# Attention layer of a four-layer GNN kernel: greatest logits, attended rows, bias and tanh of a chunk kept in PSUM in place of SBUF

## The chip, the cores and the metric

The kernel runs on one NeuronCore of a Trainium2 chip (trn2). The metric is the device time of one execution in microseconds; the median of the runs is given. Lower is better.

## What is computed

The reference is four graph layers over 3125 nodes with 96 features and 53125 directed edges (two copies of 25000 and one self loop for each node). Each layer takes the layer-normed, clipped node features and adds its result to them. The layers are a three-step graph convolution, an edge-message layer, the attention layer (the one that the diff touches) and a mean-aggregation layer. The attention layer, cut to what matters:

```python
h = x @ W
a_src, a_dst = h @ att_src, h @ att_dst
e = leaky_relu(a_src[src] + a_dst[dst], 0.2)
m = segment_max(e, dst)
e = exp(e - m[dst])
denom = segment_sum(e, dst)
alpha = e / (denom[dst] + 1e-16)
out = segment_sum(h[src] * alpha[:, None], dst)
return tanh(out + bias)
```

## The kernel before, in words

The 3125 nodes are 25 blocks of P = 125, one node to a partition. A table CT (fp16) holds for each pair of source and target node how many edges join them: partition = source lane, then 25 source blocks, then the 3125 targets. The sparse layers are thus dense products with that table.

The attention layer works on chunks k of targets (DST): first one of 125 nodes, then six of 500. For each chunk it passes over the 25 source blocks i, so there are 175 steps j = (k, i), in the order of STEPS. What one step does, by engine:

- ScalarE, magnitudes (L1765): att = |dst row + a_src|, SBUF to SBUF, up to two steps ahead.
- GpSimd (L596): att += the linear dst row, 125 x 500 fp32, all three operands in SBUF. This is GpSimd's only work in the stage, and it does it 175 times.
- ScalarE, exponent (L1773): exp of it, from SBUF into one of three PSUM banks.
- VectorE, weights (L1146): min(exp, bound) times the counts, PSUM and SBUF to SBUF.
- TensorE (L1569): the product with the source block's rows HS, accumulated in PSUM over the 25 steps of a chunk. There are six att buffers in the ring (SLOTS).

VectorE also finds the greatest key of each target's sources, 33 steps ahead of the weights (B + LEAD): greatest (L1121, L1125) takes counts from SBUF and `side` in PSUM and writes `side` again. For the last 33 steps nothing of that is left to do. So VectorE's order is: greatest(j + 33), weights(j), greatest(j + 34), weights(j + 1), and so on. Three pieces are put between these, once for each chunk, and they are what the change touches:

- dst_terms(k + 1), at step i = 18 of chunk k (L1134 to L1138): reduces the transposed maxima (PSA, in PSUM) to `top`, one number per node, and makes of it the greatest logit, and of that the column dst_lin. L1135, L1136, L1137 and L1138 work on 125 x 4 elements (four blocks of a chunk).
- normalized(k − 1), at step i = 10 of chunk k (L1153 to L1157): the attended sums of a chunk, transposed by TensorE into outT (PSUM), divided by their weights (L1155), plus the bias row (L1157). The result is OX, in SBUF.
- add_attention(k − 1), at step i = 14 (L1163): X += OX, after ScalarE's tanh of OX (L1785, tanh_of, at step i = 13 in ScalarE's order).

Each VectorE instruction of these chains waits for the one before it (link).

TensorE's pieces around them: transposed_max(k + 1) behind the matmuls of step 16 (L1536), dst_terms_rows(k + 1) behind those of step 18 (L1540, 16 small matmuls that spread dst_abs and dst_lin over the lanes into the banks abs_row and lin_row), out_transposed(k − 1) behind step 6 (L1555). outT is a view of the bank abs_row, so TensorE writes that bank for both purposes. ScalarE copies the two rows to SBUF (rows_to_sbuf, L1757) before step 23 of a chunk and the attended sums (out_to_sbuf, L1780) at step 7.

The order on every engine is written out by hand, with semaphores between the engines.

Of the kernel before, what the change touches and what calls it, by code (L numbers as in the profile page):

```python
# [17 lines left out]
ALU = mybir.AluOpType  # L18
# [4 lines left out]
N, E, D, DE = 3125, 53125, 96, 4  # L23
P = 125
# [18 lines left out]
DST = PB[-1:] + PB[:-1]  # L43
# [17 lines left out]
NEG_SLOPE, SOFTMAX_EPS = 0.2, 1e-16  # L61
# [8 lines left out]
def build_program(nc, x, dst_tiles, src_tiles, dst_lanes, dst_runs, src_runs, src_last_steps, edge_attr_T, weights_T,  # L70
# [3 lines left out]
    with ctx:  # L74
# [3 lines left out]
        def sem(name):  # L78
            return ctx.enter_context(nc.semaphore(name))
# [31 lines left out]
        X = sb("X", [P, B, D], fp32)  # L111
# [6 lines left out]
        ROWS = ROWS_all[0:P, :, :]  # L118
# [3 lines left out]
        lnm = sb("lnm", [P, B], fp32)  # L122
# [10 lines left out]
        take = carver(CT_words[:, NWORDS - SETUP:NWORDS])  # L133
# [11 lines left out]
        take = carver(AR)  # L145
# [21 lines left out]
        def hot(s):  # L167
# [4 lines left out]
        take = carver(AR)  # L172
# [20 lines left out]
        take = carver(CT_words[:, LENT * NPAD // 2:])  # L193
# [12 lines left out]
        take = carver(AR)  # L206
# [1 line left out]
        acc = take(P, 500)  # L208
        att = take(P, SLOTS * 500).rearrange("p (s n) -> p s n", s=SLOTS)
        dst_rows = take(P, 4 * 500).rearrange("p (s r n) -> p s r n", s=2, r=2)  # L210
        OX = take(P, 4 * D).rearrange("p (c d) -> p c d", c=4)
        outF = take(D + 1, 500)
        a_src_abs, a_src_lin, a_src_key = take(P, B), take(P, B), take(P, B)
        ends = take(P, 2)
# [40 lines left out]

        PSO = [PS[0:D + 1, 512 * k:512 * k + 512] for k in range(2)]
        EXPS = [PS[0:P, 512 * k:512 * k + 512] for k in range(2, 5)]
        side = PS[0:P, 2560:3072]
        lin_row, abs_row = PS[0:P, 3072:3584], PS[0:P, 3584:4096]
        PSA = lin_row.rearrange("p (c n) -> p c n", c=4)  # L260
        outT = abs_row.rearrange("p (c n) -> p c n", c=4)

        att_w = sem("att_w")
        ends_ready, ends_psum = sem("ends_ready"), sem("ends_psum")
# [1 line left out]
            sem("att_cols"), sem("max_step"), sem("acc_T"), sem("terms_ready"), sem("row_psum"), sem("row_sbuf"))  # L266
        abs_done, att_added, exp_done, w_done, att_psum = (
            sem("abs_done"), sem("att_added"), sem("exp_done"), sem("w_done"), sem("att_psum"))
        out_sbuf, out_T, out_read = sem("out_sbuf"), sem("out_T"), sem("out_read")
        ox_ready, tanh_done = sem("ox_ready"), sem("tanh_done")  # L270
        d_zero = [sem(f"d_zero{k}") for k in range(5)]
        zeros_set = sem("zeros_set")
# [27 lines left out]
        def reach(eng, s, v):  # L300

            if not isinstance(v, int) or v > 0:
                eng.wait_ge(s, v)
# [302 lines left out]
        def _(dve):  # L606
            chain = [0]

            def link(ins):
                chain[0] += 1  # L610
                ins.then_inc(dve_chain, 1)
                dve.wait_ge(dve_chain, chain[0])
# [99 lines left out]
            def over_blocks(v, nb=B):  # L712
                return v.unsqueeze(2).to_broadcast([P, nb, D])

            def over_nodes(v, nb=B):
                return v.to_broadcast([P, nb, D])
# [411 lines left out]
            def dst_terms(k):  # L1128

                n0, nn = DST[k]  # L1130
                nc_, bl = nn // P, slice(n0 // P, (n0 + nn) // P)
                top = cmax[:, bl]
                dve.wait_ge(acc_T, k + 1)
                link(dve.tensor_reduce(top, PSA[:, 0:nc_, 0:P], AX.X, ALU.max))  # L1134
                link(dve.tensor_scalar(top, top, 0.5, span, ALU.subtract, ALU.mult))  # L1135
                link(dve.scalar_tensor_tensor(top, top, ends[:, 1:2], a_dst[:, bl], ALU.subtract, ALU.add))  # L1136
                link(dve.scalar_tensor_tensor(top, top, NEG_SLOPE, top, ALU.mult, ALU.max))  # L1137
                dve.scalar_tensor_tensor(dst_lin[:, bl], a_dst[:, bl], 0.5 + 0.5 * NEG_SLOPE, top, ALU.mult, ALU.subtract  # L1138
                                         ).then_inc(terms_ready, 1)

# [8 lines left out]
            def normalized(k):  # L1149

                nc_ = DST[k][1] // P
                dve.wait_ge(out_T, k + 1)
                link(dve.tensor_scalar(lnm[:, 0:nc_], outT[:, 0:nc_, D:D + 1].rearrange("p k o -> p (k o)"), SOFTMAX_EPS, None, ALU.add))  # L1153
                link(dve.reciprocal(lnm[:, 0:nc_], lnm[:, 0:nc_]))
                dve.tensor_tensor(OX[:, 0:nc_, :], outT[:, 0:nc_, 0:D], over_blocks(lnm[:, 0:nc_], nc_), ALU.mult).then_inc(out_read, 1)  # L1155
                dve.wait_ge(out_read, k + 1)
                dve.tensor_tensor(OX[:, 0:nc_, :], OX[:, 0:nc_, :], over_nodes(ROWS[:, 2:3, :], nc_), ALU.add).then_inc(ox_ready, 1)  # L1157

            def add_attention(k):
                n0, nn = DST[k]  # L1160
                bl = slice(n0 // P, (n0 + nn) // P)
                dve.wait_ge(tanh_done, k + 1)
                link(dve.tensor_tensor(X[:, bl, :], X[:, bl, :], OX[:, 0:nn // P, :], ALU.add))  # L1163

            for j in range(B):
                greatest(j)
# [77 lines left out]
        def _(pe):  # L1244
# [296 lines left out]

            def dst_terms_rows(k):
                n0, nn = DST[k]
                reach(pe, out_read, k - 1)
                pe.wait_ge(terms_ready, k + 1)
                for row, col in ((abs_row, dst_abs), (lin_row, dst_lin)):
                    for c in range(nn // P):
                        last = over_lanes(row[:, c * P:(c + 1) * P], col[:, n0 // P + c:n0 // P + c + 1])
                    last.then_inc(row_psum, 1)
# [37 lines left out]
        def _(act):  # L1587
# [193 lines left out]

            def tanh_of(k):
                act.wait_ge(ox_ready, k + 1)
                ox = OX[:, 0:DST[k][1] // P, :]
                act.activation(ox, ox, ACT.Tanh).then_inc(tanh_done, 1)  # L1785

            act.wait_ge(att_cols, 1)
# [60 lines left out]
```

## Time and profile before

| What | Value |
|---|---|
| median of 3 runs | 1704.28 us (1700.93 to 1705.10) |
| profiled execution: its own time | 1699.38 us |
| profiled execution: its span | 1697.5 us |
| mean granted TensorE clock | 0.877 |
| busy: TensorE | 1344.4 us (79%) |
| busy: VectorE | 1262.2 us (74%) |
| busy: GpSimd | 843.4 us (50%) |
| busy: ScalarE | 758.8 us (45%) |
| chain that ended last, by engine | VectorE 33%, TensorE 26%, GpSimd 18%, issue 11% |

The profiled execution is one run under the hardware profiler; its time lies below the three timed runs. The span is from its first to its last recorded instruction. Busy shares are means over stages with different limits. The attention stage runs from about 1310 to 1578 us of the span. In the rows below PE is TensorE's matmul, DVE VectorE, ACT ScalarE, POOL GpSimd; L1157 is line 1157 of the kernel. In an instruction's operands "arena" is the SBUF region from which most work buffers are carved, OX, cmax, att and acc among them, "PS" is PSUM, "counts_T" the count table and "dinv" the SBUF tensor that holds a_dst in this layer.

### The profile page before, as it was taken

Reading aid. Unit: us, or ns where it says so; the run is one execution under the profiler, and the core shown is the slowest. Engines: PE = TensorE matmul, PEld = TensorE weight load, DVE = VectorE, ACT = ScalarE, POOL = GpSimd, SP = SyncE. Lnnn points to the kernel's source line nnn. Section 1 sums busy time; section 2 is a strip of 40 time slices with the busy share of each in tenths; the row PEclk is TensorE's granted clock in tenths of the full one; section 3 lists DMA queues with packets and bytes.
Section 4 is the critical chain, followed back from the end, with each engine's and each line's share of the span. In section 5 each row is a group of like instructions: output and inputs, shape, how many; then the busy total and the mean of one; then the engine's idle time right before and its main releaser. Section 6 shows DMA issues by size and latency. Waiting matters only on the chain.

```text
span 1697.5 us, 25005 instructions
## 1 busy us (share of the span) xinstructions
PE 1344.4 (79%) x6709; PEld 838.4 (49%) x6709; DVE 1262.2 (74%) x3813; ACT 758.8 (45%) x1398; POOL 843.4 (50%) x658
## 2 busy tenths in 40 slices
PE   5566675798989966899999999999622578888594
PEld 4233333455555555566777767677422322222352
DVE  8899999614140263689999899897678999996636
ACT  0599887453534421233333333233101679899110
POOL 2832333000000048888878788888652478888001
PEclk9888879999999975899999999999556589899797
DMA  3011111262323025344444444444423000000001
GB/s 52 14 48 45 46 43 57 84 173 92 110 74 107 23 55 117 95 126 123 115 122 127 126 120 124 118 121 126 93 58 75 0 1 1 1 0 1 3 1 29
DMA packets 108713, 120.69 MB, mean 71 GB/s; under 512 B 58116, under 2 KB 100834, under 8 KB 108635
## 3 DMA queue, kind: packets, MB, share of 16 engines
q1 hardware_dynamic: 75291, 89.60, 18.4%
q0 software_dynamic: 33344, 30.15, 7.5%
q8 instruction: 36, 0.59, 0.1%
q14 instruction: 42, 0.34, 0.1%
HBM read 66.74 MB, written 52.47 MB: 70 GB/s over the span
## 4 chain that ended last, share of the span: by engine, by line
DVE 33%; PE 26%; POOL 18%; issue 11%; DMA 7%; ACT 5%; DVEq 0%; ACTq 0%; SPq 0%; POOLq 0%
POOL arena L567 17%; PE PS L1342 12%; DVE arena L689 7%; DVE arena L688 5%; DMA arena<-src_part,counts_T 4%; DVE PS L1125 4%; DVE arena L1146 3%; DMA arena<-dst_runs,row_of 2%; PE PS L1380 2%; PE PS L1320 2%; PE PS L1331 2%; ACT arena L1765 2%; PE PS L1386 1%; DVE arena L986 1%; ACT PS L1773 1%
## 5 line engine op out<-in xcount | busy, mean ns | idle before, releaser
L567 POOL DMA_INDIRECT arena<-src_part,counts_T x345 | 437.3, 1268 | 105.2 <-issue 94.5
L1290 PE MATMUL PS<-arena 125*125 125x500 f16 x588 | 168.5, 448 | 97.6 <-DVE arena L689 75.0
L596 POOL TENSOR_TENSOR arena<-arena 125x500 f32<-125x500 f32 (+1 forms) x175 | 196.3, 1153 | 91.3 <-ACT arena L1765 90.4
L1342 PE MATMUL PS<-counts_T,arena 125*96 125x500 f16 (+1 forms) x1050 | 213.3, 359 | 6.7 <-DVE arena L793 6.7
L1569 PE MATMUL PS<-arena 125*97 125x500 f32 (+1 forms) x350 | 179.0, 617 | 41.2 <-DVE arena L1146 34.5
L689 DVE TENSOR_SCALAR arena<-arena 125x500 f16<-125x500 int16 x588 | 203.4, 346 | 0.0
L528 POOL DMA_INDIRECT arena<-dst_runs,row_of x50 | 107.4, 2147 | 160.4 <-ACT arena L1634 148.9
L1735 ACT ACTIVATE arena<-arena 125x480 f32<-125x480 f32 x85 | 51.3, 604 | 301.1 <-DVE arena L1010 301.0
L1290 PEld LDWEIGHTS PS<-arena 125*125 125x125 bf16 x588 | 93.2, 161 | 172.9 <-issue 148.1
L1342 PEld LDWEIGHTS PS<-counts_T,arena 125*96 125x96 f16 x1050 | 118.7, 125 | 103.8 <-issue 31.2
L1498 PE MATMUL PS<-arena,counts_T 125*96 125x500 f16 x380 | 151.4, 398 | 19.9 <-DVE arena L962 19.2
L688 DVE TENSOR_SCALAR arena<-arena 125x125 bf16<-125x125 int16 x588 | 153.6, 261 | 9.5 <-PE PS L1290 9.4
L825 DVE TENSOR_TENSOR arena<-PS,arena 125x384 f32<-125x384 f32 (+1 forms) x21 | 10.8, 515 | 191.0 <-PE PS L1353 190.9
L542 POOL TENSOR_TENSOR arena<-X,lnm 125x480 f32<-125x480 f32 x5 | 4.9, 987 | 291.9 <-DVE lnm L859 291.9
L1499 PE MATMUL PS<-arena,counts_T 125*96 125x500 f16 x380 | 147.6, 388 | 0.0
L986 DVE SCALAR_TENSOR_TENSOR arena<-arena 125x96 f32<-125x96 f32 x424 | 133.7, 315 | 1.0 <-ACT arena L1735 0.7
L972 DVE SCALAR_TENSOR_TENSOR arena<-arena 125x96 f32<-125x96 f32 x424 | 133.5, 315 | 0.1
L1471 PEld LDWEIGHTS PS<-W,counts_T 96*125 96x125 f32 x850 | 110.3, 195 | 38.9 <-issue 35.3
L1569 PEld LDWEIGHTS PS<-arena 125*97 125x97 f32 x350 | 52.5, 186 | 154.4 <-DVE arena L1146 136.3
L962 DVE TENSOR_SCALAR arena<-counts_T,node_id 125x500 f16<-125x500 int16 x380 | 121.5, 383 | 2.4
L1765 ACT ACTIVATE arena<-arena 125x500 f32<-125x500 f32 (+1 forms) x175 | 115.1, 659 | 14.7 <-PE PS L1569 14.5
L1146 DVE SCALAR_TENSOR_TENSOR arena<-PS,counts_T 125x500 f32<-125x500 f32 (+1 forms) x175 | 107.1, 615 | 18.7 <-ACT PS L1773 18.2
(344 smaller groups left out, 2596.1 us busy)
## 6 DMA issues: line engine op xcount, KB each, us to landing
dst_part_at_first_edge<-zeros SPq DMA_DIRECT2D x120, 170.0 KB, 2.0
arena<-dst_part_at_first_edge SPq DMA_DIRECT2D x85, 240.0 KB, 2.9
running_sums<-arena SPq DMA_DIRECT2D x85, 240.0 KB, 3.1
arena<-src_part,counts_T POOLq DMA_INDIRECT x345
counts_T<-src_last_steps SPq DMA_DIRECT2D x21, 250.0 KB, 3.7
lent_counts<-counts_T SPq DMA_DIRECT2D x6, 732.4 KB
counts_T<-lent_counts SPq DMA_DIRECT2D x6, 732.4 KB
X<-x SPq DMA_DIRECT2D x2, 1125.0 KB
```

The costliest lines, as they stand in the source:

```text
L567: pool.indirect_dma_start(out=Z[:, slot, k, :], out_offset=None, in_=P_dram, in_offset=bass.IndirectOffsetOnAxis(ap=src_idx[:, i * G + k:i ...
L596: pool.tensor_tensor(v, v, dst_rows[:, k % 2, 0, 0:nn], ALU.add).then_inc(att_added, 1)
L688: dve.tensor_scalar(onehotL[:, r, :], iota_w[:, 0:P], keyL[:, s:s + 1], None, ALU.is_equal)
L689: dve.tensor_scalar(onehotR[r], iota_w[:, :], keyR[:, s:s + 1], None, ALU.is_equal).then_inc(onehots, 1)
L986: dve.scalar_tensor_tensor(SO[:, slot, k, :], prev, same[:, bass.ds(i * G + k, 1)], y, ALU.mult, ALU.add).then_inc(s_step, 1)
L1146: dve.scalar_tensor_tensor(att[:, j % SLOTS, 0:nn], EXPS[j % ESLOTS][:, 0:nn], WEIGHT_BOUND, CT[:, i, n0:n0 + nn], ALU.min, ALU.mult).then ...
L1290: pe.matmul(PS[0:P, bass.ds(regs[j], B * W)], onehotL[:, hot(s), :], onehotR[hot(s)], start=False, stop=True, skip_group_check=True).then_ ...
L1342: last = pe.matmul(PS[0:D, 512 * (k % 2):512 * (k % 2) + nn], SPL[:, s, b, :] if isinstance(b, int) else SPL[:, s, bass.ds(b, 1), :].rearr ...
L1498: pe.matmul(gathered, PH[:, 0, b, :], src_hot[hot_slot(q, b)], start=b == 0, stop=False)
L1499: pe.matmul(gathered, PH[:, 1, b, :], src_hot[hot_slot(q, b)], start=False, stop=b == B - 1).then_inc(src_hots_used, 1)
L1569: pe.matmul(PSO[k % 2][:, 0:nn], HS[:, i, :], att[:, j % SLOTS, 0:nn], start=i == 0, stop=i == B - 1).then_inc(att_psum, 1)
L1765: act.activation(att[:, j % SLOTS, 0:nn], dst_rows[:, k % 2, 1, 0:nn], ACT.Abs, bias=a_src_abs[:, i:i + 1]).then_inc(abs_done, 1)
```

## The change

`top`, the working value of dst_terms, goes to four PSUM columns (`tops`) in the bank of `side`. The logit is written to cmax in SBUF, and the leaky-relu result of it to `top`. OX is gone: normalized divides the attended sums in place in outT and adds the bias there, ScalarE takes the tanh in place there, and add_attention adds from there to X. TensorE may overwrite that bank with the next rows only when X has been added to: its wait in dst_terms_rows is on the new semaphore x_added in place of out_read.

```diff
-        OX = take(P, 4 * D).rearrange("p (c d) -> p c d", c=4)
...
-        side = PS[0:P, 2560:3072]
+        side, tops = PS[0:P, 2560:3060], PS[0:P, 3064:3068]
...
+        attended = outT[:, :, 0:D]
...
-                top = cmax[:, bl]
+                top, logit = tops[:, 0:nc_], cmax[:, bl]
                 dve.wait_ge(acc_T, k + 1)
                 link(dve.tensor_reduce(top, PSA[:, 0:nc_, 0:P], AX.X, ALU.max))
                 link(dve.tensor_scalar(top, top, 0.5, span, ALU.subtract, ALU.mult))
-                link(dve.scalar_tensor_tensor(top, top, ends[:, 1:2], a_dst[:, bl], ALU.subtract, ALU.add))
-                link(dve.scalar_tensor_tensor(top, top, NEG_SLOPE, top, ALU.mult, ALU.max))
+                link(dve.scalar_tensor_tensor(logit, top, ends[:, 1:2], a_dst[:, bl], ALU.subtract, ALU.add))
+                link(dve.scalar_tensor_tensor(top, logit, NEG_SLOPE, logit, ALU.mult, ALU.max))
...
-                dve.tensor_tensor(OX[:, 0:nc_, :], outT[:, 0:nc_, 0:D], over_blocks(lnm[:, 0:nc_], nc_), ALU.mult).then_inc(out_read, 1)
-                dve.wait_ge(out_read, k + 1)
-                dve.tensor_tensor(OX[:, 0:nc_, :], OX[:, 0:nc_, :], over_nodes(ROWS[:, 2:3, :], nc_), ALU.add).then_inc(ox_ready, 1)
+                ox = attended[:, 0:nc_, :]
+                link(dve.tensor_tensor(ox, ox, over_blocks(lnm[:, 0:nc_], nc_), ALU.mult))
+                dve.tensor_tensor(ox, ox, over_nodes(ROWS[:, 2:3, :], nc_), ALU.add).then_inc(ox_ready, 1)
...
-                link(dve.tensor_tensor(X[:, bl, :], X[:, bl, :], OX[:, 0:nn // P, :], ALU.add))
+                dve.tensor_tensor(X[:, bl, :], attended[:, 0:nn // P, :], X[:, bl, :], ALU.add).then_inc(x_added, 1)
+                dve.wait_ge(x_added, k + 1)
...
-                reach(pe, out_read, k - 1)
+                reach(pe, x_added, k - 1)
...
-                ox = OX[:, 0:DST[k][1] // P, :]
+                ox = attended[:, 0:DST[k][1] // P, :]
```

No instruction changes its place; what changes is where operands lie. On VectorE, dst_terms of a chunk of 500, which stands behind the weights of step 18 (before with -, changed with +; the names left of <- are written, those right of it read, pointer scalars included):

```order
-L1134 TENSOR_REDUCE arena<-PS 125x4
-L1135 TENSOR_SCALAR arena<-arena 125x4
-L1136 SCALAR_TENSOR_TENSOR arena<-arena,dinv 125x4
-L1137 SCALAR_TENSOR_TENSOR arena<-arena 125x4
-L1138 SCALAR_TENSOR_TENSOR arena<-dinv,arena 125x4
+L1134 TENSOR_REDUCE PS<-PS 125x4
+L1135 TENSOR_SCALAR PS<-PS,arena 125x4
+L1136 SCALAR_TENSOR_TENSOR arena<-PS,arena,dinv 125x4
+L1137 SCALAR_TENSOR_TENSOR PS<-arena 125x4
+L1138 SCALAR_TENSOR_TENSOR arena<-dinv,PS 125x4
```

L1134, L1135 and L1137 now write PSUM, L1135, L1136 and L1138 read it; L1137 still reads its tensor (twice) from SBUF.

On VectorE, normalized and add_attention of a chunk of 500, with the semaphores they wait for, before:

```order
L1154 RECIPROCAL lnm<-lnm 125x4 [waits dve_chain]
L1155 TENSOR_TENSOR arena<-PS,lnm 125x384 [waits dve_chain]
L1157 TENSOR_TENSOR arena<-arena,node_row_params 125x384 [waits out_read]
...
L1163 TENSOR_TENSOR X<-X,arena 125x384 [waits tanh_done]
```

and changed (the division is now on line 1156, since the file has one line more ahead of it):

```order
L1154 RECIPROCAL lnm<-lnm 125x4 [waits dve_chain]
L1156 TENSOR_TENSOR PS<-PS,lnm 125x4x96 [waits dve_chain]
L1157 TENSOR_TENSOR PS<-PS,node_row_params 125x4x96 [waits dve_chain]
...
L1163 TENSOR_TENSOR X<-PS,X 125x384 [waits tanh_done]
```

All three keep their places and sizes and have one SBUF tensor among their inputs in place of one or two.

## Rows read from the trace of the kernel before

**Rows 1.** Busy time by stretch: start:end, length, then us and instructions of each engine, clock.

```profile
1387.00:1393.00 6.00, 6.00 (x20) 3.88 (x19) 4.66 (x9) 3.35 (x6) 0.64 (x1) 0.60 0.01 1
...
1408.00:1445.00 37.00, 30.62 (x76) 10.07 (x76) 36.23 (x63) 34.05 (x58) 32.51 (x27) 0.95 0.00 1
...
1541.00:1578.00 37.00, 29.80 (x64) 7.90 (x62) 21.65 (x37) 32.26 (x55) 30.05 (x25) 1.00 0.00 1
```

**Rows 2.** What VectorE waited for, 1340 to 1541 us: us, times, longest.

```profile
DVE arena L1146 <- ACT PS L1773: 6.4, 5, 2.0
DVE arena L1134 <- PE PS L1536: 1.4, 3, 0.5
```

**Rows 3.** VectorE's timeline, second and third chunk: start us, us, instruction.

```profile
1367.42 3.57 DVE L1157 TENSOR_TENSOR arena<-arena,node_row_params 125x96 f32<-125x96 f32 x1
...
1382.11 1.20 DVE L1135 TENSOR_SCALAR arena<-arena 125x4 f32<-125x4 f32 x1
1383.35 1.16 DVE L1136 SCALAR_TENSOR_TENSOR arena<-arena,dinv 125x4 f32<-125x4 f32 x1
1384.54 1.16 DVE L1137 SCALAR_TENSOR_TENSOR arena<-arena 125x4 f32<-125x4 f32 x1
```

**Rows 4.** VectorE's timeline where GpSimd is idle, before and behind its additions.

```profile
1321.34 0.21 DVE L1135 TENSOR_SCALAR arena<-arena 125x1 f32<-125x1 f32 x1
...
1576.44 0.56 DVE L1157 TENSOR_TENSOR arena<-arena,node_row_params 125x384 f32<-125x384 f32 x1
```

**Rows 5.** GpSimd's timeline (in brackets: idle before it, and what ended that).

```profile
1369.62 1.25 POOL L596 TENSOR_TENSOR arena<-arena 125x500 f32<-125x500 f32 x1
...
1371.98 1.24 POOL L596 TENSOR_TENSOR arena<-arena 125x500 f32<-125x500 f32 x1 [1.11 <-ACT arena L1765]
...
1383.24 1.25 POOL L596 TENSOR_TENSOR arena<-arena 125x500 f32<-125x500 f32 x1
...
1384.45 1.24 POOL L596 TENSOR_TENSOR arena<-arena 125x500 f32<-125x500 f32 x1
```

**Rows 6.** VectorE's groups by form, 1340 to 1580 us: busy us, mean ns, idle before.

```profile
L1135 DVE TENSOR_SCALAR arena<-arena 125x4 f32<-125x4 f32 x6 | 3.8, 631 | 0.2
L1136 DVE SCALAR_TENSOR_TENSOR arena<-arena,dinv 125x4 f32<-125x4 f32 x6 | 4.4, 728 | 0.2
L1137 DVE SCALAR_TENSOR_TENSOR arena<-arena 125x4 f32<-125x4 f32 x6 | 4.0, 664 | 0.2
L1155 DVE TENSOR_TENSOR arena<-PS,lnm 125x384 f32<-125x384 f32 x6 | 3.4, 559 | 0.2
L1155 DVE TENSOR_TENSOR arena<-PS,lnm 125x96 f32<-125x96 f32 x1 | 0.3, 258 | 0.0
L1157 DVE TENSOR_TENSOR arena<-arena,node_row_params 125x384 f32<-125x384 f32 x6 | 4.8, 800 | 0.2
L1157 DVE TENSOR_TENSOR arena<-arena,node_row_params 125x96 f32<-125x96 f32 x1 | 3.6, 3571 | 0.0
L1163 DVE TENSOR_TENSOR X<-X,arena 125x384 f32<-125x384 f32 x6 | 6.0, 1008 | 0.6 <-ACT arena L1785 0.6
L1163 DVE TENSOR_TENSOR X<-X,arena 125x96 f32<-125x96 f32 x1 | 0.6, 611 | 0.0
```

**Rows 7.** Two lines by source, whole trace: count, duration ns least/median/greatest, first and last start.

```profile
L1125 DVE SCALAR_TENSOR_TENSOR PS<-counts_T,arena,PS x161: 351/730/744, 1311.1 to 1527.8; 125x500 f32<-125x500 f16 x138, 125x125 f32<-125x125 f16 x23
...
L1146 DVE SCALAR_TENSOR_TENSOR arena<-PS,counts_T x175: 273/669/682, 1329.0 to 1572.2; 125x500 f32<-125x500 f32 x150, 125x125 f32<-125x125 f32 x25
```

**Rows 8.** Timeline of TensorE and VectorE around the rows of a chunk, and in the last.

```profile
1386.05 3.69 PE L1540 MATMUL PS<-ident,arena 125*125 125x125 f32 x16 [3.42 <-DVE arena L1138]
...
1392.82 0.68 DVE L1146 SCALAR_TENSOR_TENSOR arena<-PS,counts_T 125x500 f32<-125x500 f32 x1 [1.34 <-ACT PS L1773]
...
1424.06 1.98 PE L1540 MATMUL PS<-ident,arena 125*125 125x125 f32 x16
...
1544.28 0.68 DVE L1146 SCALAR_TENSOR_TENSOR arena<-PS,counts_T 125x500 f32<-125x500 f32 x1 [0.52 <-ACT PS L1773]
```

More of the change, by code:

```diff
@@ L268, in build_program @@
             sem("abs_done"), sem("att_added"), sem("exp_done"), sem("w_done"), sem("att_psum"))
-        out_sbuf, out_T, out_read = sem("out_sbuf"), sem("out_T"), sem("out_read")
+        out_sbuf, out_T, x_added = sem("out_sbuf"), sem("out_T"), sem("x_added")
         ox_ready, tanh_done = sem("ox_ready"), sem("tanh_done")
```

## The prediction

> **What bounds the kernel now.** I read the page first: VectorE is the largest single engine on the chain that ended last, and two of its lines there, L1125 and L1146, belong to the attention stage, the only stage the diff touches. Next the stretches of that stage [rows 1]. In a typical tile of 500 nodes (1408 to 1445 us) VectorE is busy 36.23 of 37.00 us, ScalarE 34.05, GpSimd 32.51, TensorE 30.62; in the last tile (1541 to 1578 us), where no greatest() is left, VectorE falls to 21.65 and ScalarE leads. So VectorE sets the pace until about 1540 us. Its waits say the same [rows 2]: from 1340 to 1541 us it waited 6.4 us for ScalarE's exponentials and 1.4 us for TensorE's transposes, under 4% of 201 us. A microsecond taken off VectorE before 1540 us is a microsecond of the span unless another engine takes over.
>
> Then the instructions that the change touches [rows 3]. L1135, L1136 and L1137 work on four numbers per partition, yet around 1382 us they take 1.20, 1.16 and 1.16 us; without GpSimd at work beside them the first takes 0.21 us [rows 4]. They end at 1383.31, 1384.51 and 1385.70, just behind the moments at which a GpSimd addition gives way to the next, 1383.24 and 1384.45, and the end of the last [rows 5]. L1157 at 1367.42 takes 3.57 us for 96 elements: it ends at 1370.99, when GpSimd has run out of work (its addition from 1369.62 ends at 1370.87, and the next starts at 1371.98) [rows 3, 5]. These are not computing times, they are waits for GpSimd.
>
> Which VectorE instructions suffer? In the list by form [rows 6], those with all tensor operands in SBUF vary: L1135 (means 631 ns), L1136 (728), L1137 (664), L1157 (800; once 3571), L1163 (1008; once 611). L1155, whose tensor comes from PSUM, stands at 559 ns. The two lines that run 161 and 175 times in the stage, mostly beside the same GpSimd additions, L1125 and L1146, take one tensor from SBUF and one from PSUM and never pass 744 and 682 ns [rows 7]. The Trainium skill ("SBUF — State Buffer", "Who interferes with whom") says that VectorE with at most one SBUF input, outside its 2-port modes, does not contend with GpSimd, and that with two it does; by that rule, the trace agrees. It also says there that whichever takes the shared pair first keeps it for one whole instruction and the other blocks; L1157 at 1367.42 passed over two changes of instruction, so here the row says more than the rule.
>
> **The change, part by part.** The floors are the same instructions without GpSimd: L1135 0.21 us [rows 4], L1157 and L1163 0.56 us for 384 elements [rows 4], 0.26 us for 96 elements (L1155's small form); for L1136 I take L1135's 0.21 also.
> 1. L1135 and L1136 get their tensor from PSUM (L1136 its second from SBUF, the form of L1125). Six tiles: (631 − 210) x 6 = 2.5 us and (728 − 210) x 6 = 3.1 us. Saved: 5.6.
> 2. L1157 reads PSUM and one SBUF row: (800 − 560) x 6 = 1.4, and 3.57 − 0.26 = 3.3 for the small tile. About 0.2 of it lies in the last tile, where ScalarE paces and hides it. Saved: 4.5.
> 3. L1163 reads PSUM and X: (1008 − 560) x 6 = 2.7, and 0.61 − 0.26 = 0.35. Saved: 3.0.
> 4. L1137 keeps both tensor inputs in SBUF (logit twice) and is now the one instruction of the stage that can still wait so. Today its waits are (664 − 160) x 6 = 3.0 us. When it comes at a random moment of a GpSimd addition of 1.2 us (spacing of [rows 5]), it waits 0.6 on average, 3.6 in all. Added: 0.6. Ends: −3.0 (no wait) and +16.8 (each as long as the worst wait seen, 3.3). I take 0.6, since all but one of the waits in [rows 3, 6] fit one addition or less.
> 5. Five VectorE instructions a tile now write PSUM. The nearest pair is L1125 (to PSUM, 730 ns median) and L1146 (to SBUF, 669 ns) [rows 7], which also differ in input type: 0 to 0.06 us each, 30 to 35 of them, 0 to 2 us, and nothing shows a gain. Taken: +0.8. The Trainium skill ("VectorE: DVE Perf Modes", "The TRN2 errata") gives PSUM-source VectorE instructions 62 more cycles at 0.96 GHz than SBUF-source ones, an estimate of 0.065 us each, so some 2 us for the same 30: a rule against this change. The trace does not bear it out: L1155 from PSUM and L1157 from SBUF both take 0.56 us [rows 4, 6].
> 6. Follow-on. In the tile of 1382 us TensorE stood 3.42 us while VectorE was held, the granted clock was 0.60 in 1387 to 1393 us (most of it at 1.2 GHz, the lower level) [rows 1], the 16 small matmuls of dst_terms_rows took 3.69 us, and VectorE then waited 1.34 us for ScalarE; the same 16 took 1.98 us at 1424 us, where VectorE had been held shortly [rows 8]. Rows like the one with 1.34 us occur twice in the stage. I take half: −1.3. Ends: 0 and −2.7.
> 7. At no cost: TensorE's wait on x_added in place of out_read. In order, it is followed by weights of later steps, which VectorE issues after add_attention (i = 14 against i = 18), so it is met when TensorE arrives. If it were late, dst_terms_rows and all matmuls behind it would stand, and with them ScalarE's rows_to_sbuf. The wait on x_added on VectorE replaces one of the same kind. ScalarE's tanh from and to PSUM (0.52 us before) may move by a tenth; in front of it ScalarE has slack until 1540 us, and only the last one is on the end path. No DMA or GpSimd instruction changes.
>
> Sum: −5.6 −4.5 −3.0 +0.6 +0.8 −1.3 = **−13.0 us**. Does it arrive? The next engine is ScalarE. In the last tile, where it paces, a step of VectorE is 0.52 us of waiting and 0.68 of work, 1.20 in all [rows 8], so 25 steps are 30.1 us, plus two row copies, outF and tanh at 0.5 each, 32.1 us a tile. VectorE's tile of some 36 us [rows 1] falls by some 2.2 to 34: still the pace. The last dst_terms (1532 us) is latency for all that follows, so its share counts too. Against the profiled execution's 1699.38 us that gives 1686.4. The median shown, 1704.28, lies 4.9 above that execution, and the three runs spread over 4.2 us; a level between them less 13.0 is 1689 to 1691. I say **1690.5**.
>
> **The rivals.**
> - *L1137 inherits the waits.* The instructions ahead no longer align with GpSimd, GpSimd is denser, and each L1137 waits a whole addition, 1.2 us: 7.2 instead of 3.0, and no clock gain. Saved 13.1 − 4.2 − 0.8 = 8.1: 1695. For it: the mean of 664 ns is three rows of 1.17 and three of 0.16, so half of them wait a whole addition already. Against: the other half do not. 0.14.
> - *The time turns into waits on TensorE and ScalarE.* At the lower clock TensorE takes nearly twice as long (3.69 against 1.98 us for the same 16 matmuls [rows 8]), and its 30.62 us a tile [rows 1] then exceed the 34 us of VectorE; if such spells bite more once VectorE is faster, so that the waits of [rows 2] grow by half the saving, 6.5 stay: 1697. Against: today these waits are 7.8 us in 201. 0.12.
> - *The placement does nothing for the four-number instructions* (they also take a pointer scalar from SBUF, which may be what waits). Then term 1 falls away: 7.4 saved, 1696. Against: L1125 has such a scalar and never waits. 0.04.
> - *Slower.* L1137 is passed over as L1157 was, until GpSimd runs dry. GpSimd can run some four additions ahead (six att buffers), so up to 4.8 us, six times 28.8 instead of 3.0. The others' gain of 12.3 is eaten when a wait reaches 2.55 us; at 4.8 the kernel is 13.5 slower: 1717. For it: one row in over twenty. 0.04.
>
> **How the numbers follow.** 0.3% is 5.1 us and about what a measurement of this kernel tells from no change, so faster means under 1699.2. Forecast 0.66. Of it and the first three rivals nearly all lies under 1699.2, but the second and third, started from the lower level of the runs or halved again, can stay within: faster 0.88, same 0.08, slower 0.04. The range runs from 1684.5 (term 4 at −3.0, term 6 at −2.7, low runs) to 1698.5, which takes in the first rival and most of the second.
>
> **What would show it.** After the change: L1135 and L1136 at 0.15 to 0.25 us and L1156, L1157, L1163 at 0.56 to 0.62 with hardly any spread; L1137 alone spread, up to 1.2; the stage from the first L1153 to the last some 12 us shorter, VectorE still at 96% until its last greatest(). Wrong would be: L1137 over 2 us, L1135 or L1163 still over 1 us, or VectorE's wait for ScalarE's exponentials risen from 6.4 to over 12 us before the last tile.

## The result

| | kernel before | changed kernel |
|---|---|---|
| median, first comparison | 1703.7 us (1700.93 to 1705.1, 4 runs) | 1683.49 us (1678.41 to 1686.74, 4 runs) |
| profiled execution, its own time | 1699.38 us | 1683.89 us |
| span | 1697.5 us | 1682.0 us |
| attention stage: first weights (L1146) to the subtraction behind the last add_attention (L1183, now L1184) | 1328.98 to 1578.18: 249.2 us | 1329.79 to 1562.57: 232.8 us |
| behind the stage, to the end of the span | 119.3 us | 119.4 us |

The ratio is 0.9887, 95% interval 0.9864 to 0.9910: faster, by 15 to 23 us. The forecast was 1690.5 us with a range down to 1684.5; the time lies 1 us under the range. Three more comparisons of the same changed kernel, told below, gave 0.9917, 0.9910 and 0.9904. The direction and the place were right. How much the change is worth, and why the measured time fell outside the range, needed the runs below.

The touched instructions in the changed kernel, grouped by form on VectorE, 1340 to 1565 us (busy us, mean ns, idle before); they answer to [rows 6]:

```profile
L1137 DVE SCALAR_TENSOR_TENSOR PS<-arena 125x4 f32<-125x4 f32 x6 | 4.6, 772 | 0.2
L1156 DVE TENSOR_TENSOR PS<-PS,lnm 125x384 f32<-125x384 f32 x6 | 3.4, 566 | 0.2
L1157 DVE TENSOR_TENSOR PS<-PS,node_row_params 125x384 f32<-125x384 f32 x6 | 3.4, 566 | 0.2
L1163 DVE TENSOR_TENSOR X<-PS,X 125x384 f32<-125x384 f32 x6 | 3.3, 547 | 0.5 <-ACT PS L1786 0.5
L1135 DVE TENSOR_SCALAR PS<-PS,arena 125x4 f32<-125x4 f32 x6 | 1.4, 230 | 0.2
L1136 DVE SCALAR_TENSOR_TENSOR arena<-PS,arena,dinv 125x4 f32<-125x4 f32 x6 | 1.3, 222 | 0.2
...
L1157 DVE TENSOR_TENSOR PS<-PS,node_row_params 125x96 f32<-125x96 f32 x1 | 0.3, 266 | 0.0
```

L1135 fell from 631 to 230 ns, L1136 from 728 to 222, L1157 from 800 (and 3571 once) to 566 (and 266), L1163 from 1008 to 547. L1137, which still reads its tensor twice from SBUF, rose from 664 to 772. The same kernel by source (count, least/median/greatest ns) shows who still has spread:

```profile
L1137 DVE SCALAR_TENSOR_TENSOR PS<-arena x7: 167/242/2762, 1322.6 to 1520.2; 125x4 f32<-125x4 f32 x6, 125x1 f32<-125x1 f32 x1
...
L1163 DVE TENSOR_TENSOR X<-PS,X x7: 244/545/557, 1373.0 to 1562.0; 125x384 f32<-125x384 f32 x6, 125x96 f32<-125x96 f32 x1
```

VectorE's waits in it from 1335 to 1526 us (us, times, longest), against 6.4 and 1.4 in [rows 2]:

```profile
DVE arena L1146 <- ACT PS L1774: 4.2, 4, 2.0
DVE PS L1134 <- PE PS L1537: 0.4, 1, 0.4
```

Two chunks by stretch (length, then busy us of TensorE, its weight loads, VectorE, ScalarE and GpSimd, clock), which answer to [rows 1]:

```profile
1403.00:1438.00 35.00, 30.41 (x76) 9.84 (x76) 34.72 (x62) 33.84 (x58) 31.89 (x27) 0.95 0.00 1
...
1473.00:1508.00 35.00, 28.70 (x75) 8.97 (x75) 34.76 (x60) 32.50 (x55) 30.38 (x26) 1.00 0.00 0
```

VectorE is still the busiest engine of a chunk, 34.7 of 35 us. ScalarE did not take over.

The one large wait that is left, on VectorE's and on GpSimd's timeline (start, length):

```profile
1379.43 2.76 DVE L1137 SCALAR_TENSOR_TENSOR PS<-arena 125x4 f32<-125x4 f32 x1
```

```profile
1378.50 3.67 POOL L596 TENSOR_TENSOR arena<-arena 125x500 f32<-125x500 f32 x3
```

The additions follow one another without a pause until 1382.17 (the line shows the last three), and L1137 ends at 1382.19, when GpSimd has nothing left. It was passed over at two changes from one addition to the next, as L1157 at 1367.42 was in [rows 3, 5]. L1137 over 2 us is one of the signs of being wrong that the prediction named; it came in one of six chunks.

### The profile page after: what moved, and what is told of

It is laid out like the page before. It is cut to its first block, busy times and chain, and to the rows that moved or that the text cites. A ratio compares the mean times of both kernels' runs of the same rounds, so it can differ in the third digit from the quotient of the medians.

```text
span 1682.0 us, 25005 instructions
## 1 busy us (share of the span) xinstructions
PE 1339.6 (80%) x6709; PEld 835.3 (50%) x6709; DVE 1246.7 (74%) x3813; ACT 758.9 (45%) x1398; POOL 837.8 (50%) x658
## 4 chain that ended last, share of the span: by engine, by line
DVE 34%; PE 26%; POOL 17%; issue 11%; DMA 7%; ACT 4%; DVEq 0%; ACTq 0%; SPq 0%; POOLq 0%
POOL arena L567 16%; PE PS L1343 12%; DVE arena L689 7%; DVE arena L688 5%; DVE PS L1125 5%; DMA arena<-src_part,counts_T 5%; DVE arena L1146 4%; DMA arena<-dst_runs,row_of 2%; PE PS L1381 2%; PE PS L1321 2%; PE PS L1332 2%; DVE arena L986 1%; ACT arena L1766 1%; PE PS L1387 1%; PE PS L1354 1%
## 5 line engine op out<-in xcount | busy, mean ns | idle before, releaser
L1499 PE MATMUL PS<-arena,counts_T 125*96 125x500 f16 x380 | 151.3, 398 | 18.9 <-DVE arena L962 18.8
L1146 DVE SCALAR_TENSOR_TENSOR arena<-PS,counts_T 125x500 f32<-125x500 f32 (+1 forms) x175 | 107.3, 616 | 16.2 <-ACT PS L1774 16.0
```

The source lines that it names most:

```text
L1146: dve.scalar_tensor_tensor(att[:, j % SLOTS, 0:nn], EXPS[j % ESLOTS][:, 0:nn], WEIGHT_BOUND, CT[:, i, n0:n0 + nn], ALU.min, ALU.mult).then ...
L1499: pe.matmul(gathered, PH[:, 0, b, :], src_hot[hot_slot(q, b)], start=b == 0, stop=False)
```

## The experiments

The runs below change or repeat one of the two kernels, each with its expectation as it was written before the run. In all of them "lock wait" is my word for the time by which a touched VectorE instruction exceeds its length without GpSimd (L1135 0.23, L1136 0.22, L1137 and L1138 0.16, L1157 and L1163 0.56 for 384 elements and 0.26 for 96), summed over a profile's stage from its timeline. "Other waits" are VectorE's waits for ScalarE and TensorE in the stage, up to its last microsecond. Ratios are to the kernel before on the same chip; stage and waits come from one profiled execution of each kernel, the medians from all its executions.

| kernel | stage us | lock wait us | other waits us | median us | ratio (95%) |
|---|---|---|---|---|---|
| before | 249.2 | 16.5 | 22.1 | 1703.7 | |
| before_again | 250.3 | 16.7 | 22.6 | 1700.45 | 0.9995 (0.9984 to 1.0006) |
| attended_only | 245.4 | 12.4 | 22.4 | 1697.53 | 0.9974 (0.9964 to 0.9984) |
| tops_only | 237.2 | 8.8 | 18.4 | 1691.88 | 0.9945 (0.9932 to 0.9958) |
| changed kernel | 232.8 | 3.6 | 19.2 | 1683.49 | 0.9887 (0.9864 to 0.9910) |
| after_again | 235.6 | 5.5 | 19.8 | 1687.16 | 0.9917 (0.9904 to 0.9931) |
| after_third | 235.0 | 5.3 | 19.4 | 1687.40 | 0.9910 (0.9891 to 0.9930) |
| after_fourth | 234.2 | 5.0 | 18.9 | 1685.40 | 0.9904 (0.9882 to 0.9926) |
| logit_twice | 230.0 | 0 | 18.6 | 1685.48 | 0.9896 (0.9874 to 0.9917) |
| logit_twice_again | 230.2 | 0 | 18.4 | 1679.63 | 0.9873 (0.9856 to 0.9891) |
| reduce_four_times | 247.3 | 1.6 | 21.9 | 1702.92 | 0.9995 (0.9981 to 1.0008) |
| before_short_add | 228.1 | 0 | 18.4 | 1679.33 | 0.9871 (0.9844 to 0.9897) |
| after_short_add | 228.4 | 0 | 18.6 | 1679.08 | 0.9865 (0.9838 to 0.9891) |
| scale_from_sbuf | 230.0 | 0 | 18.6 | 1682.43 (one run) | |

### How steady are the two kernels?

before_again and after_again are the two kernels unchanged.

> The kernel before, unchanged, against itself: the floor of the comparison. Ratio 1.000 within 0.3%. Open question: the profiled execution of before (1699.4 us) lay 4.3 us under the median of its runs, that of the changed kernel at its median. If the level of a run simply wanders, this profile shows the attention stage (first weights at L1146 to the subtraction at L1183) at 249 us within 1 us wherever the total lands, and the difference between totals sits elsewhere. If the stage itself wanders (other phase between VectorE and GpSimd, other waits), it shows 245 to 255 us, with L1135, L1136, L1137, L1157 and L1163 of other lengths.

> The changed kernel, unchanged, timed in more rounds. Theory A (the change is worth what its profile's stage shows, 249.2 less 232.8 = 16.4 us): ratio 0.990. Theory B (the profiled execution of before was a lucky one, the typical gain is 20 us or more because typical waits of before are longer than those I counted): ratio 0.988 or less. L1137 again the only line with spread.

Measured: the stage of before wanders by 1 us (249.2 and 250.3), that of the changed kernel by 3 (232.8 to 235.6). Inside it the waits change place. In before_again, VectorE by form, 1340 to 1590 us:

```profile
L1136 DVE SCALAR_TENSOR_TENSOR arena<-arena,dinv 125x4 f32<-125x4 f32 x6 | 6.2, 1041 | 0.2
L1137 DVE SCALAR_TENSOR_TENSOR arena<-arena 125x4 f32<-125x4 f32 x6 | 6.0, 998 | 0.2
L1163 DVE TENSOR_TENSOR X<-X,arena 125x384 f32<-125x384 f32 x6 | 5.7, 954 | 0.6 <-ACT arena L1785 0.6
L1157 DVE TENSOR_TENSOR arena<-arena,node_row_params 125x384 f32<-125x384 f32 x6 | 4.5, 746 | 0.2
L1135 DVE TENSOR_SCALAR arena<-arena 125x4 f32<-125x4 f32 x6 | 3.6, 606 | 0.2
L1157 DVE TENSOR_TENSOR arena<-arena,node_row_params 125x96 f32<-125x96 f32 x1 | 1.1, 1057 | 0.0
```

L1136 and L1137 wait more than in [rows 6] (1041 and 998 ns against 728 and 664), the small L1157 much less (1057 against 3571), and the sum is the same, 16.7 against 16.5 us. after_again came out at 14.1 us of gain by its ratio, nearer to theory A's 16.4 than to theory B's 20 or more, though theory A's ratio of 0.990 lies just outside the interval of 0.9904 to 0.9931. So the profiled execution of before was not a lucky one; theory B falls.

Much of the scatter of the totals lies outside the stage. A profiled execution's own time less its stage is 1450.2 and 1451.6 us for the kernel before, 1449.8 to 1453.7 for the changed kernel, and 1446 to 1458 over all the runs here, with no order by kernel. What lies behind the stage alone runs from 116.1 to 122.3 us; the near equal 119.3 and 119.4 in the first table are two draws from that.

after_third and after_fourth repeat the changed kernel beside logit_twice.

> The changed kernel once more, beside logit_twice on the same chip. Its gain was 20 us in four runs (interval 15 to 23) and 14.1 us in five (interval 12 to 16). If the true gain is near 15, this gives a ratio of 0.990 to 0.992; if the first comparison was the typical one, 0.988 to 0.989.

> The changed kernel as the neighbour of logit_twice_again on the same chip: ratio 0.990 to 0.992, stage 233 to 236 us.

Their ratios, 0.9910 and 0.9904, are gains of 15 and 16 us. The mean of the four ratios is 0.9905, 16 us; the stage means differ by 249.8 − 234.4 = 15.4 us. The first comparison, 20 us, was the highest of four draws, and it held the lowest run of all, 1678.41; of the others only one, at 1680.4, came near it.

### The two halves of the change

attended_only is the changed kernel with the edit shown here, so that only the attended rows are in PSUM. tops_only is the kernel before with those lines of the change that concern `tops`, `top` and `logit`, so that only the greatest logits are.

```diff
-                top, logit = tops[:, 0:nc_], cmax[:, bl]
+                top = logit = cmax[:, bl]
```

> Only the attended rows, bias and tanh in PSUM; the greatest logits stay in SBUF. By the sum: L1157 and L1163 at 0.57 and 0.55 us without spread (7.5 us saved), L1135, L1136, L1137 as long as before (8.6 us of waits in all). If waits are independent, ratio 0.9956 (7.5 us). If following waits shrink with each microsecond of stall removed, 9 us, ratio 0.9947. If the waits only move to the instructions that are left, under 4 us, ratio over 0.9977.

> Only the greatest logits in PSUM; OX stays in SBUF. By the sum: L1135 and L1136 at 0.22 us (5.5 us saved), L1137 waits 3 to 5 us in six tiles, L1157 and L1163 as long as before. 5 us in all, ratio 0.9971; with shorter TensorE pauses ahead of dst_terms_rows and the clock kept, 8 us, ratio 0.9953. Together with attended_only the parts should give 12.5 us by the sum, and the full change 16 to 20: if the two parts measured alone add up to clearly less than the whole, the rest comes from waits that need both stalls gone.

Measured: 4.4 us (interval 2.7 to 6.1) and 9.4 us (7.1 to 11.6), together 13.8, about the 14.1 of the whole change in the same comparison. But the shares are the reverse of my terms, 7.5 and 5.5. attended_only, VectorE by form:

```profile
L1135 DVE TENSOR_SCALAR arena<-arena 125x4 f32<-125x4 f32 x6 | 5.6, 934 | 0.2
L1136 DVE SCALAR_TENSOR_TENSOR arena<-arena,dinv 125x4 f32<-125x4 f32 x6 | 5.3, 882 | 0.2
L1137 DVE SCALAR_TENSOR_TENSOR arena<-arena 125x4 f32<-125x4 f32 x6 | 5.0, 832 | 0.2
L1157 DVE TENSOR_TENSOR PS<-PS,node_row_params 125x384 f32<-125x384 f32 x6 | 3.4, 566 | 0.2
L1163 DVE TENSOR_TENSOR X<-PS,X 125x384 f32<-125x384 f32 x6 | 3.3, 548 | 0.5 <-ACT PS L1786 0.5
```

The three small instructions wait 12.2 us here in place of the 8.5 of [rows 6] (12.4 and 16.5 of lock wait with all lines). That looks as if waits taken from one place came back in another, but before_again has the same 12.2 us on these three lines with nothing moved. One L1135, at 1379.80 us, takes 3.29 us: the long wait that L1157 had in the profiled before, on the small chunk's sums, sits one piece further on. tops_only, the same view:

```profile
L1157 DVE TENSOR_TENSOR arena<-arena,node_row_params 125x384 f32<-125x384 f32 x6 | 5.4, 899 | 0.2
L1137 DVE SCALAR_TENSOR_TENSOR PS<-arena 125x4 f32<-125x4 f32 x6 | 5.3, 879 | 0.2
L1163 DVE TENSOR_TENSOR X<-X,arena 125x384 f32<-125x384 f32 x6 | 4.0, 663 | 0.6 <-ACT arena L1785 0.6
...
L1163 DVE TENSOR_TENSOR X<-X,arena 125x96 f32<-125x96 f32 x1 | 1.2, 1183 | 0.0
L1157 DVE TENSOR_TENSOR arena<-arena,node_row_params 125x96 f32<-125x96 f32 x1 | 1.2, 1166 | 0.0
```

How the lock waits share out among the lines differs from one execution of the kernel before to the next. L1157 and L1163 have 7.8 us of them in the profiled before and 4.3 in before_again, which ran on the chip of the two halves. Against before_again attended_only removes just these 4.3, and tops_only removes the 7.2 of L1135 and L1136 and 0.7 more. So nothing here shows that a wait removed in one place comes back in another. Where L1135 is held to the end of an addition, L1136 starts just behind it and waits for nearly the whole next one, and so does L1137 [rows 3, 5]; that makes this chain the dearer place.

The other waits tell the halves apart more sharply. With attended_only they stay at 22.4 us; with tops_only they fall to 18.4, as low as without any lock wait. The stage of tops_only, 237.2 us, is 12.6 us under that of before, more than the 9.4 of its totals; the rest of that profiled execution was the longest of all, 1458 us, so by this one profile the size of the half is open by some 3 us.

### No GpSimd, no difference

Both kernels with GpSimd's addition over one column of 500; the other columns go on without the linear row.

```diff
-                pool.tensor_tensor(v, v, dst_rows[:, k % 2, 0, 0:nn], ALU.add).then_inc(att_added, 1)
+                pool.tensor_tensor(v[:, 0:1], v[:, 0:1], dst_rows[:, k % 2, 0, 0:1], ALU.add).then_inc(att_added, 1)
```

> The kernel before with GpSimd's addition of the linear row cut to one column of 500 (the other columns are left without it). Theory A (VectorE's long instructions are waits for GpSimd's long additions): L1135, L1136 and L1137 at 0.16 to 0.25 us, L1157 and L1163 at 0.56, in every tile. Theory B (they are waits for ScalarE, for a bank or for the semaphore chain): they stay at 0.5 to 3.6 us as in the kernel before.

> The changed kernel with the same cut of GpSimd's addition to one column of 500. Theory A: nothing is left for the change to remove, so its time equals that of before_short_add within 2 us. Theory B (PSUM operands are of themselves faster or slower on VectorE or ScalarE): the two differ by more than 2 us; PSUM dearer by 0.065 us an instruction would show as 2 us slower.

Measured: 1679.33 and 1679.08 us, stages 228.1 and 228.4. VectorE by form in before_short_add, operands in SBUF as in the kernel before:

```profile
L1157 DVE TENSOR_TENSOR arena<-arena,node_row_params 125x384 f32<-125x384 f32 x6 | 3.4, 560 | 0.2
L1163 DVE TENSOR_TENSOR X<-X,arena 125x384 f32<-125x384 f32 x6 | 3.3, 548 | 0.6 <-ACT arena L1785 0.6
L1135 DVE TENSOR_SCALAR arena<-arena 125x4 f32<-125x4 f32 x6 | 1.4, 229 | 0.2
L1136 DVE SCALAR_TENSOR_TENSOR arena<-arena,dinv 125x4 f32<-125x4 f32 x6 | 1.3, 223 | 0.2
L1137 DVE SCALAR_TENSOR_TENSOR arena<-arena 125x4 f32<-125x4 f32 x6 | 1.0, 162 | 0.2
```

and in after_short_add, in PSUM:

```profile
L1157 DVE TENSOR_TENSOR PS<-PS,node_row_params 125x384 f32<-125x384 f32 x6 | 3.4, 566 | 0.2
L1163 DVE TENSOR_TENSOR X<-PS,X 125x384 f32<-125x384 f32 x6 | 3.3, 547 | 0.5 <-ACT PS L1786 0.5
L1135 DVE TENSOR_SCALAR PS<-PS,arena 125x4 f32<-125x4 f32 x6 | 1.4, 229 | 0.2
L1136 DVE SCALAR_TENSOR_TENSOR arena<-PS,arena,dinv 125x4 f32<-125x4 f32 x6 | 1.3, 222 | 0.2
L1137 DVE SCALAR_TENSOR_TENSOR PS<-arena 125x4 f32<-125x4 f32 x6 | 1.0, 171 | 0.2
```

Theory A holds on both counts. With GpSimd's long additions gone every excess is gone, so the excesses were waits for them. An operand in PSUM costs 0 to 0.009 us an instruction here.

The 0.065 us that the prediction estimated from the table of the Trainium skill ("VectorE: DVE Perf Modes", "The TRN2 errata") did not appear.

The whole change is worth nothing measurable without GpSimd's long additions beside it.

### A stall of known length

From the changed kernel, the reduction of dst_terms is issued four times in place of once.

```diff
                 link(dve.tensor_reduce(top, PSA[:, 0:nc_, 0:P], AX.X, ALU.max))
+                link(dve.tensor_reduce(top, PSA[:, 0:nc_, 0:P], AX.X, ALU.max))
+                link(dve.tensor_reduce(top, PSA[:, 0:nc_, 0:P], AX.X, ALU.max))
+                link(dve.tensor_reduce(top, PSA[:, 0:nc_, 0:P], AX.X, ALU.max))
```

> From the changed kernel: the reduction at L1134 is issued four times in place of once, with the same output. That is a VectorE stall of known length, 3 x 0.71 us in six tiles and 3 x 0.33 in the small one, 13.8 us, that has nothing to do with GpSimd. Theory A (a stall of VectorE costs itself only): 13.8 us over the changed kernel. Theory B (each stall also lets TensorE idle and its clock fall, and that costs VectorE a wait for ScalarE of 1.3 us or more in a tile): 16 to 22 us over it. If VectorE had slack, less than 12.

Measured: 1702.92 us, 15.5 us over after_third on the same chip. In the stage, 18 reductions of 0.687 us with a gap of 0.03 are 12.9 us (the small chunk's 1.0 lies ahead of it), and the stage grew by 247.3 − 234.4 = 12.9. But lock waits fell by 3.3 us at the same time (L1137, now on L1140):

```profile
L1140 DVE SCALAR_TENSOR_TENSOR PS<-arena 125x4 f32<-125x4 f32 x6 | 2.6, 435 | 0.2
```

so the added stall cost more than its length: other waits rose from 19.3 to 21.9 us. On average a microsecond of stall costs about 1.3: (249.8 − 228.5) / 16.6 = 1.28 from the lock waits (228.5 is logit_twice's 230.1 less its extra instruction's 1.6), and (12.9 + 3.3 x 1.28) / 12.9 = 1.33 here. Theory B is right in kind, its size just under the range given. This rests on the profiles: by the ratios of the totals the added cost is 14.5 us, uncertain by some 4, which does not tell 13.8 from 16.

It is an average, and not a price for any stall. The halves give 4.4 us of stage for 4.2 us of lock wait removed from L1157 and L1163 (attended_only, other waits unmoved), and 12.6 for 7.8 removed, nearly all of it in dst_terms (tops_only, other waits down by 4.0), with one profile each. The surcharge lies with stalls in dst_terms, where TensorE waits for the last instruction, L1138, before it can go on to the rows and the matmuls behind them.

Where that comes from shows in the last dst_terms of three profiles. In before_again (TensorE, then VectorE; in brackets the idle time before):

```profile
1539.58 3.69 PE L1540 MATMUL PS<-ident,arena 125*125 125x125 f32 x16 [3.00 <-DVE arena L1138]
...
1546.35 0.68 DVE L1146 SCALAR_TENSOR_TENSOR arena<-PS,counts_T 125x500 f32<-125x500 f32 x1 [4.57 <-ACT PS L1773]
```

In the profiled before, the same place:

```profile
1536.44 1.98 PE L1540 MATMUL PS<-ident,arena 125*125 125x125 f32 x16 [2.79 <-DVE arena L1138]
...
1540.66 0.68 DVE L1146 SCALAR_TENSOR_TENSOR arena<-PS,counts_T 125x500 f32<-125x500 f32 x1 [2.03 <-ACT PS L1773]
```

In after_again:

```profile
1525.92 1.98 PE L1541 MATMUL PS<-ident,arena 125*125 125x125 f32 x16 [0.93 <-DVE arena L1138]
...
1530.15 0.68 DVE L1146 SCALAR_TENSOR_TENSOR arena<-PS,counts_T 125x500 f32<-125x500 f32 x1 [2.03 <-ACT PS L1774]
```

TensorE stood 3.00, 2.79 and 0.93 us. The granted clock over the 16 matmuls (before_again, before, after_again; it is the column behind GpSimd's):

```profile
1539.00:1544.00 5.00, 4.42 (x18) 3.90 (x19) 2.74 (x6) 1.86 (x3) 0.22 (x1) 0.50 0.01 2
```

```profile
1536.00:1541.00 5.00, 4.56 (x23) 3.00 (x24) 2.94 (x7) 3.49 (x6) 0.87 (x2) 1.00 0.01 2
```

```profile
1523.00:1528.00 5.00, 4.07 (x24) 2.66 (x24) 4.60 (x10) 4.78 (x10) 4.96 (x5) 1.00 0.00 0
```

At a granted clock of 0.50, the 1.2 GHz level, the 16 matmuls take 1.7 us more, and VectorE waits 4.57 us. At 1.00, 2.4 GHz, it waits 2.03 us, whether TensorE had stood 2.79 us (before) or 0.93 (after_again). So the extra wait comes with the lower clock, and a long pause of TensorE is not always followed by it. Of the five chunks from 1380 us on, these 16 matmuls took 2.7 to 3.7 us in place of 1.98 in two of before, four of before_again, four of attended_only, none of tops_only, and one, one, two and one of the changed kernel's four profiles. With reduce_four_times, where the stall has nothing to do with GpSimd, it is all five, 2.5 to 3.2 us. TensorE's pauses ahead of them were 0.9 to 1.6 us in tops_only, and 2.45 to 3.6 in before_again, attended_only and reduce_four_times. In the changed kernel the chunk of the one long L1137 is among the slowed ones each time, behind pauses of 3.0 to 3.1 us.

### Taking the last lock wait away

From the changed kernel:

```diff
-                link(dve.scalar_tensor_tensor(top, logit, NEG_SLOPE, logit, ALU.mult, ALU.max))
+                link(dve.scalar_tensor_tensor(top, top, ends[:, 1:2], a_dst[:, bl], ALU.subtract, ALU.add))
+                link(dve.scalar_tensor_tensor(top, top, NEG_SLOPE, logit, ALU.mult, ALU.max))
```

The logit is computed a second time, into PSUM, so that the leaky-relu reads one input from each memory.

> From the changed kernel: the logit is computed twice, once to SBUF and once in place in PSUM, so that the leaky-relu at the line after L1137 takes one input from each and no VectorE instruction of the stage reads two tensors from SBUF. Costs one more instruction of 0.25 us in six tiles, 1.5 us. Theory A (L1137 is the last instruction that waits for GpSimd; it waited 3.7 and 5.5 us in the two profiles): all five at 0.15 to 0.25 us without spread, the stage 2 to 4 us shorter than the changed kernel's, ratio about 0.9900 where the changed kernel stands at 0.9917. Theory B (waits move to any instruction left): spread appears in L1157, L1163 or L1138, no gain.

> logit_twice once more. Its stage was 230.0 us where the changed kernel's three profiles have 232.8, 235.6 and 235.0, but the ratios (0.9896 and 0.9910) overlap. If the stage is what counts, 4 to 5 us under the changed kernel here, ratio 0.988 to 0.989, and all lines again without spread.

Measured in logit_twice, VectorE by form (L1137 is now the second logit, L1138 the leaky-relu):

```profile
L1137 DVE SCALAR_TENSOR_TENSOR PS<-PS,arena,dinv 125x4 f32<-125x4 f32 x6 | 1.4, 230 | 0.2
...
L1138 DVE SCALAR_TENSOR_TENSOR PS<-PS,arena 125x4 f32<-125x4 f32 x6 | 1.0, 171 | 0.2
```

No touched instruction has any spread left, and the stage is 230.0 and 230.2 us where the changed kernel's four profiles have 232.8 to 235.6. The totals are 1685.48 us against the changed kernel's 1687.40 beside it, and 1679.63 against 1685.40; the ratios to the kernel before are 0.9896 and 0.9873 against 0.9910 and 0.9904. The intervals overlap in each pair, so by the totals alone the gain over the changed kernel (2 and 6 us) is likely and not shown; the stage shows 4.3 us. By its ratios it is the fastest complete kernel of the study. In the stage one more instruction is the better bargain: 1.6 us against 4.9 of waiting and what follows it.

### Why did L1135 wait, with one tensor input?

In the kernel before, L1135 read one tensor from SBUF, wrote SBUF, and waited. In this run, logit_twice is changed in the reduction and in L1135, so that L1135 reads SBUF and writes PSUM:

```diff
-                link(dve.tensor_reduce(top, PSA[:, 0:nc_, 0:P], AX.X, ALU.max))
-                link(dve.tensor_scalar(top, top, 0.5, span, ALU.subtract, ALU.mult))
+                link(dve.tensor_reduce(logit, PSA[:, 0:nc_, 0:P], AX.X, ALU.max))
+                link(dve.tensor_scalar(top, logit, 0.5, span, ALU.subtract, ALU.mult))
```

> From logit_twice: the reduction writes SBUF, and L1135 reads its one tensor from there and writes PSUM. It tells why L1135 waited in the kernel before, though it has only one tensor input. Theory A (what counts is a second tensor read or a doubled read and write, both in SBUF): with its output in PSUM it does not wait, 0.23 us in all six tiles. Theory B (any read of SBUF by this operation waits): it waits again, 0.2 to 1.2 us and more.

```profile
L1135 DVE TENSOR_SCALAR PS<-arena 125x4 f32<-125x4 f32 x6 | 1.4, 226 | 0.2
```

Theory A's result came: with SBUF in and PSUM out it does not wait, 225 to 228 ns in all six. In the kernel before, SBUF in and SBUF out, it had 631 and in before_again 606. It is one profile, of a kernel whose time is from one run.

Input and output both in SBUF is not enough to make an instruction wait: the reciprocal L1154 has both there, on the same 125x4 elements, and takes 0.18 us in every profile, the kernel before included. So "those with all tensor operands in SBUF vary" in the prediction holds for the lines it names and not for this one. No run here shows what sets L1135 apart from it.

## Why the prediction was right and where it was wrong

The step that failed is term 6, the follow-on: it was put at −1.3 us and measured −3.1. With it failed the lower end of the range, which left only about 1 us for the scatter of a median of four runs. The rest of the mechanism held.

1. **What bounds the stage**: right. VectorE sets the pace until its last greatest(), and a gain there reaches the end. The time behind the stage changes from execution to execution and not with the kernel. From the first L1153 to the last the stage is 16.0 us shorter, where some 12 were forecast.
2. **Which instructions wait, and that PSUM ends it**: right, for every line named. The short-add pair shows that GpSimd's addition is the whole cause.
3. **Terms 1 to 3, 13.1 us off**: right together with term 4, but the shares were not firm. In a second profile of before they are 7.2, 1.7 and 2.4 in place of 5.6, 4.5 and 3.0 and L1137 has 5.0 in place of 3.0, with the same total. The halves alone gave 9.4 and 4.4 us, not 5.5 and 7.5. A small slip beside it: the floor of 0.21 us is L1135's with one element; with four it is 0.23.
4. **Term 4, L1137**: 3.6 us forecast; 3.6, 5.5, 5.3 and 5.0 measured. That the first is exact is luck. The model of a random moment in one addition has no wait over 1.2 us; measured is one of 2.5 to 2.6, in the same chunk in all four profiles, and 1.0 to 3.0 us for the other five together, where the model gives 3.0. The rival "slower" has its mechanism there, once in six. Together with terms 1 to 3, lock waits fell from 16.6 to 4.9, 11.7 us, where 12.5 were forecast (13.1 less 0.6).
5. **Term 5, PSUM writes**: forecast +0.8; by the lines of the short-add pair some 0.1 to 0.2, and the two stages differ by 0.3. The pair I took, L1125 and L1146, differs in input type as well, and that pair is all I had.
6. **Term 6, the follow-on**: forecast −1.3, lower end −2.7; other waits fell from 22.4 to 19.3, −3.1. This is the term that was mis-sized. I counted only the two waits of 1.34 us in the profile that I had and took half. The waits for ScalarE behind slowed rows come in other chunks and other sizes too, 4.57 in place of 2.03 us in the last chunk of before_again. Over the stage the surcharge was about 0.3 us per microsecond of stall, and it came with the stalls in dst_terms.
7. **Term 7, at no cost**: borne out in what can be seen. In all four profiles of the changed kernel the rows of dst_terms_rows wait for L1138, never for add_attention.
8. **The range.** Four comparisons put the gain at 16 us and the stage at 15.4, where my sum said 13.0. That is 3 us of the 7 by which the median lies under 1690.5: 1.8 from term 6, 0.7 from term 5, less 0.8 from terms 1 to 4; the 1.3 left are less than the stage of the changed kernel varies by. The other 4 did not come back in three repeats and are put down to scatter. The range did not hold them: its lower end took the lowest ends of terms 4 and 6, 18.0 us in all, and about 1 us for low runs, though the changed kernel's runs spread over 4 to 12 us within a comparison. With the gain of the repeats the median of before less 16 is 1687 to 1688, inside the range; the measured 1683.49 is outside.

Of the other rivals, the time did not turn into waits on ScalarE or TensorE (they fell), and the pointer scalar in SBUF is not what waits (L1135 and L1136 have it and stand at 0.23 and 0.22).

## What to carry to other kernels

When a few-element VectorE instruction shows a microsecond, look at where its tensors lie and at what GpSimd runs beside it: reading one tensor from PSUM in place of SBUF took the wait away in every line tried here, at under 0.01 us of its own, and in the stage it paid even where it needed an instruction more. Read the waits of a stage as one sum, not line by line: two executions of one kernel had the same sum and shared it out quite differently. And ask of a stall on the pacing engine which engine it holds. In attended_only, where the stalls taken away were in normalized and add_attention, a microsecond of them was worth about its length. In dst_terms, where TensorE has to wait for the last instruction, it was worth more, by the waits that came back to VectorE.

## What the runs showed of the hardware that was not expected

- A waiting VectorE instruction can be passed over when GpSimd goes from one addition to the next on end: 3.57 us (L1157 of before), 3.29 (L1135 of attended_only), 2.64 to 2.79 (L1137 of all four profiles of the changed kernel), always while the first chunk of 500 is worked on, against additions of 1.2 us. before_again and tops_only have no such case. Why most are let in at the next change and these are not stays open.
- L1135, which reads one tensor, waits for GpSimd with input and output in SBUF (631 and 606 ns against 229 without the long addition) and does not with its output in PSUM (226 ns, one profile). The reciprocal L1154, also one input and output in SBUF, never waits (0.16 to 0.18 us in every profile).
- Of the 22 pauses of 2.45 to 3.6 us that TensorE made ahead of these 16 matmuls, 19 were followed by slowed ones (2.5 to 3.7 us for the 16) and three were not: 2.79 (before), 2.79 (before_again) and 2.93 us (attended_only), with the 16 matmuls at 1.98 us. One shorter pause, 1.52 us in after_third, was followed by slowed ones (3.43 us). The first set of such matmuls, about 1347 us, is not counted here.
- From or to PSUM, VectorE's lengths here equal those with SBUF within 0.01 us: 566 against 560 ns for 384 elements, 230 against 229 for four.
